# Causal scores from 32 partitions, masked keys first on POOL, logits in the output's bank, and the normalised rows turned one unit later

**Profiler page.** How to read it: one execution, slowest core, us unless ns; L and a number is a source line. 1 busy time by engine, 2 the same in 40 slices (tenths; PEclk the granted TensorE clock), 3 DMA queues, 4 the chain that set the end, 5 groups by cost and what they waited for, 6 DMA issues and landing times.

```text
span 1919.1 us, 37648 instructions
## 1 busy us (share of the span) xinstructions
PE 1690.0 (88%) x14488; PEld 1479.9 (77%) x14488; DVE 1214.1 (63%) x2597; ACT 873.5 (46%) x1594; POOL 539.2 (28%) x752
## 2 busy tenths in 40 slices
PE   4889889889883399999689999899999999999995
PEld 3778778778783388888578888788878888788884
DVE  3678678678783766666454665655666555666465
ACT  3454445445541433343244555544555445555353
POOL 0244344345353444445411111111011111210101
PEclk9999899999996699999889999999999999999997
DMA  3121121121210222222200000000000000000000
GB/s 100 31 88 38 58 84 40 57 84 45 68 58 28 93 70 69 68 67 70 64 12 12 12 12 23 23 23 23 12 23 12 23 23 12 23 12 1 12 12 22
DMA packets 56603, 77.00 MB, mean 40 GB/s; under 512 B 6990, under 2 KB 47567, under 8 KB 56304
## 3 DMA queue, kind: packets, MB, share of 16 engines
q1 hardware_dynamic: 46592, 48.13, 8.4%
q0 software_dynamic: 9840, 26.48, 3.9%
HBM read 48.12 MB, written 27.47 MB: 39 GB/s over the span
## 4 chain that ended last, share of the span: by engine, by line
PE 55%; DVE 5%; ACT 4%; issue 1%; POOL 0%; DMA 0%; ACTq 0%; DVEq 0%; POOLq 0%
PE c_ps_s L89 3%; PE c_ps_t L1873 3%; PE c_ps_s L91 3%; PE c_ps_s L90 3%; PE c_ps_t L1874 3%; PE c_ps_t L1878 3%; PE c_ps_t L1772 3%; ACT c_prob L1688 3%; DVE c_nmax L1932 2%; PE c_ps_o L1785 2%; PE c_ps_o L1790 2%; PE c_ps_o L1786 2%; PE b_ps_y L91 2%; PE b_ps_y L90 2%; PE b_ps_y L89 2%; PE b_ps_h L90 2%
## 5 line engine op out<-in xcount | busy, mean ns | idle before, releaser
L1928 DVE TENSOR_TENSOR c_ptl<-c_ps_t,c_pth 128x512 f16<-128x512 f32 (+3 forms) x160 | 93.5, 605 | 118.3 <-ACT c_pth L1683 117.4
L1683 ACT ACTIVATE c_pth<-c_ps_t 128x512 f16<-128x512 f32 (+3 forms) x160 | 81.0, 534 | 168.7 <-PE c_ps_t L1772 168.7
L2034 DVE TENSOR_TENSOR c_hl<-c_sq,c_hh 128x512 fp32r<-128x512 f32 x128 | 88.5, 692 | 86.5 <-ACT c_hh L1737 85.5
L1631 POOL TENSOR_TENSOR c_ve<-c_mv,g_eps 128x1 f32<-128x1 f32 x64 | 13.5, 211 | 442.3 <-DVE c_mv L2001 442.3
L1785 PE MATMUL c_ps_o<-c_vh,c_pth 128*128 128x256 f16 x544 | 128.6, 275 | 9.9 <-ACT c_pth L1683 9.0
L1688 ACT ACTIVATE c_prob<-c_ps_s,c_nmax 128x128 f32<-128x128 f32 (+7 forms) x64 | 74.6, 1166 | 124.5 <-DVE c_nmax L1932 124.5
L1786 PE MATMUL c_ps_o<-c_vl,c_pth 128*128 128x256 f16 x544 | 127.9, 273 | 0.0
L89 PE MATMUL c_ps_s<-c_xh,c_eh 128*128 128x512 f32 (+3 forms) x320 | 121.8, 381 | 6.5 <-DVE c_el L1949 6.5
L1932 DVE TENSOR_REDUCE c_nmax<-c_ps_s 128x1 f32<-128x128 f32 (+7 forms) x64 | 82.3, 1286 | 62.9 <-PE c_ps_s L1767 62.9
L91 PE MATMUL c_ps_s<-c_xh,c_el 128*128 128x512 f32 (+3 forms) x320 | 117.2, 366 | 0.0
L877 DVE TENSOR_TENSOR a_ptl<-a_ps_t,a_pth 128x512 f16<-128x512 f32 x160 | 103.2, 685 | 21.7 <-ACT a_pth L476 20.6
(11 more groups left out here) (358 smaller groups left out, 6072.7 us busy)
## 6 DMA issues: line engine op xcount, KB each, us to landing
b_xin<-routed SPq DMA_DIRECT2D x72, 129.0 KB, 2.1
a_raw<-in_xT_dram SPq DMA_DIRECT2D x32, 256.0 KB, 3.1
a_rows<-in_x_dram SPq DMA_DIRECT2D x16, 512.0 KB, 4.4
raw_w<-in_mw_dram SPq DMA_DIRECT2D x16, 512.0 KB, 5.4
c_x<-x SPq DMA_DIRECT2D x16, 512.0 KB, 3.8
out_dram<-c_fin POOLq DMA_DIRECT2D x16, 512.0 KB, 3.4
s_table<-in_table_dram SPq DMA_DIRECT2D x1, 1312.5 KB, 5.8
x<-b_x,b_ids POOLq DMA_INDIRECT x72, 2.6
```

**Timings so far.**

| | before |
|---|---|
| median of three runs (lowest, highest) | 1924.71 us (1921.4, 1925.7) |
| the profiled execution: its own time, its span | 1920.92 us, 1919.1 us |
| mean granted TensorE clock of the profiled execution | 0.949 |
| busy over the span: TensorE matmul, VectorE, ScalarE, POOL | 1690.0, 1214.1, 873.5, 539.2 us |
| chain that ended last: TensorE, VectorE, ScalarE | 55%, 5%, 4% |

**Task.**

```python
def _L0_attn_ref(hidden_states, Wq, Wk, Wv, Wo, W1, b1, W2, b2):
    initial = hidden_states[:, :CTX_LEN]
    remaining = hidden_states[:, CTX_LEN:]
    comp = jax.nn.relu(initial @ W1 + b1) @ W2 + b2
    comp = comp.reshape(B, POOL_OUT, CTX_LEN // POOL_OUT, D).mean(axis=2)
    remaining_out = _cross_attn(remaining, comp, Wq, Wk, Wv, Wo)
    initial_out = _causal_self_attn(initial, Wq, Wk, Wv, Wo)
    return jnp.concatenate([initial_out, remaining_out], axis=1)
...
x = _layernorm(x + _L0_attn_ref(x, ...), axis=-1)
...
logits = jnp.einsum('bsd,de->bse', x, Wg) + bg
top1 = jnp.argmax(probs, axis=-1)
```

**Modification.**

- Causal scores: the keys are masked to two heads in a block of 32 partitions (constant `pair`), not to four heads in a block of 64 (`head`); there are two copies of the keys instead of four. A matmul of the causal scores contracts over 32 partitions. Tile 0 has twelve matmuls of 256 columns a unit where it had six of 512; tile 1 keeps six of 512. Heads are met in another order.
- POOL makes the masked low keys (`kml`) first in its iteration, not behind the normalisation and the split.
- Logits, counts and totals (`LG`, `PF`, `TOT`) lie in the bank of the output (`ps_o`), no longer in that of the maxima (`ps_m`). The gate's matmuls come behind the projections, right ahead of the output, and behind the wait for VectorE's last read of the output; the wait for VectorE's reads of logits and counts moves there from the transpose of the maxima. VectorE reads them behind the output of the unit.
- The normalised rows are turned four units behind, not three, and the logits made five behind; the loops have one iteration more. The turned rows use the buffer of the iteration, so that both parts are always copied in one instruction.

```diff
 def turned_pieces(n):
-    pieces = [(i, tile_of(n - lag)) for i, lag in ((0, 3), (1, 1)) if tile_of(n - lag) is not None]
-    if len(pieces) == 2 and (pieces[0][1] - pieces[1][1]) % 2 == 0:
-        return [pieces]
-    return [[piece] for piece in pieces]
+    return [(i, tile_of(n - lag)) for i, lag in ((0, 4), (1, 1)) if tile_of(n - lag) is not None]
...
-        kih, kil = sb("kih", [P, KC, 4, CTX], F32R), sb("kil", [P, KC, 4, CTX], F32R)
+        kih, kil = sb("kih", [P, KC, 2, CTX], F32R), sb("kil", [P, KC, 2, CTX], F32R)
...
-        LG = ps_m[:, 128:192].rearrange("p (j a e) -> p j a e", j=4, a=2)
-        PF = ps_m[:, 192:224]
-        TOT = ps_m[:, 224:232]
-        PROJ = ps_m[:, 232:488]
+        LG = ps_o[:, 272:336].rearrange("p (j a e) -> p j a e", j=4, a=2)
+        PF = ps_o[:, 336:368]
+        TOT = ps_o[:, 368:376]
+        PROJ = ps_m[:, 128:384]
...
-                for n in range(0, UNITS + 5):
+                for n in range(0, UNITS + 6):
+                    job = job_at(n - 1)
+                    if job and job[0] == "compressed":
+                        b = job[1]
+                        pool.wait_ge(kcl_done, b + 1)
+                        pool.tensor_tensor(kml[:, :, :, :],
...
                     K = split_at(n)
                     if K is not None:
                         split_x(K)
-                    job = job_at(n - 1)
-                    if job and job[0] == "compressed":
...
                     if what == "keys":
                         act.wait_ge(ki_ready, b + 1)
-                        for a in range(4):
-                            ins = act.activation(kih[:, :, a, :], ps[:, :].rearrange("p (c k) -> p c k", c=KC), ACT.Copy, scale=c["head"][:, a:a + 1])
+                        for a in range(2):
+                            ins = act.activation(kih[:, :, a, :], ps[:, :].rearrange("p (c k) -> p c k", c=KC), ACT.Copy, scale=c["pair"][:, a:a + 1])
...
+                        parts = [((v - 2) // 2, (v - 2) % 2, slice(0, 512))] if own else [
+                            (m, v, slice(256 * m, 256 * m + 256)) for m in range(KC)]
+                        for m, s, at in parts:
+                            for nth, (qq, kk) in enumerate(((qh[0], kih), (qh[0], kil), (ql[0], kih))):
+                                for i in range(2):
+                                    rr = slice(64 * s + 32 * i, 64 * s + 32 * i + 32)
+                                    pe.matmul(out[:, 512 * i + at.start:512 * i + at.stop], qq[rr, m, q], kk[rr, m, :, keys],
+                                              start=nth == 0 and at.start == 0, stop=nth == 2, skip_group_check=True)
...
                 def turn_rows(n):
-                    t1, t3 = tile_of(n - 1), tile_of(n - 3)
+                    t1, t3 = tile_of(n - 1), tile_of(n - 4)
...
                         pe.wait_ge(max_done, u + 1)
                         if u == 0:
                             projected("values", 0, 0)
-                        routed_read(n - 1)
                         pe.transpose(MT, mx[u % 2][:, :], c["ident"][:, :]).then_inc(mt_ready, 1)
...
                     if n + 2 < UNITS:
                         scores(n + 2)
-                    g = group_done(n, 5)
-                    t = tile_of(n - 4)
-                    if (g is not None or t is not None) and not 0 <= u < UNITS:
+                    turn_rows(n)
+                    if job_at(n):
...
+                        project(*job_at(n))
+                    t = tile_of(n - 2)
+                    if t is not None:
+                        pe.wait_ge(xol_done, split[1, t])
+                        for kk in range(KC):
+                            ins = mm_split(pe, PROJ, xoh[(n - 1) % 2][:, 1, kk, :], xol[(n - 1) % 2][:, 1, kk, :], wo[0][:, kk, :], wo[1][:, kk, :],
+                                           kk == 0, kk == KC - 1)
+                        ins.then_inc(wo_ready, 1)
+                    g = group_done(n, 6)
+                    t = tile_of(n - 5)
...
+                    if n >= 0:
+                        need(pe, o_done, min(n, UNITS))
                         routed_read(n - 1)
                     if t is not None:
...
                         for kk in range(KC):
-                            pe.matmul(LG[:, t % 4, :, :].rearrange("p a e -> p (a e)"), xoh[t % 2][:, 0, kk, :], c["wg"][:, kk, :],
+                            pe.matmul(LG[:, t % 4, :, :].rearrange("p a e -> p (a e)"), xoh[(n - 1) % 2][:, 0, kk, :], c["wg"][:, kk, :],
...
+                    g = group_done(n, 5)
+                    if g is not None:
+                        dve.wait_ge(lg_ready, 4 * g + 4)
+                        dve.wait_ge(pv_ready, min(n + 1, UNITS))
+                        dve.tensor_tensor(lga[:, :, :], LG[:, :, 0, :], c["bg"][:, :].unsqueeze(1).broadcast_to([P, 4, EXPERTS]), ADD
+                                          ).then_inc(lga_done, 1)
...
+    k["pair"] = ((p // HD % 2)[:, None] == np.arange(2)[None, :]) * 1.0
```

More of the change, by code:

```diff
@@ L154, in unit_heads @@
     if v < 2:
-        return [8 * v + j for j in range(8)]
+        return [8 * m + 4 * v + 2 * i + a for i in range(2) for m in range(KC) for a in range(2)]
     if v < U0:
-        m, s = divmod(v - 2, 2)
-        return [8 * m + 4 * i + 2 * s + a for i in range(2) for a in range(2)]
+        return [4 * (v - 2) + j for j in range(4)]
     return [8 * m + 4 * i + a for i in range(2) for m in range(KC) for a in range(4)]
@@ L176, in turned_pieces @@
 def turned_pieces(n):
-    pieces = [(i, tile_of(n - lag)) for i, lag in ((0, 3), (1, 1)) if tile_of(n - lag) is not None]
-    if len(pieces) == 2 and (pieces[0][1] - pieces[1][1]) % 2 == 0:
-        return [pieces]
-    return [[piece] for piece in pieces]
+    return [(i, tile_of(n - lag)) for i, lag in ((0, 4), (1, 1)) if tile_of(n - lag) is not None]
 def turned_counts():
     counts, done = {}, 0
-    for n in range(UNITS + 5):
-        for pieces in turned_pieces(n):
+    for n in range(UNITS + 6):
+        if turned_pieces(n):
             done += 1
-            counts.update(dict.fromkeys(pieces, done))
+            counts.update(dict.fromkeys(turned_pieces(n), done))
     return counts
@@ L338, in _ @@
                 split_x(1)
-                for n in range(0, UNITS + 5):
+                for n in range(0, UNITS + 6):
[4 more added lines that the diff above has]
+                        pool.tensor_tensor(kml[:, :, :, :],
+                                           kcl[:, :, :].unsqueeze(2).broadcast_to([P, KC, 4, POOL]),
+                                           c["head"][:, :].unsqueeze(1).unsqueeze(3).broadcast_to([P, KC, 4, POOL]),
+                                           MUL).then_inc(kml_done, 1)
                     t = tile_of(n - 2)
@@ L464, in _ @@
                 split_x(1)
-                for n in range(-1, UNITS + 5):
+                for n in range(-1, UNITS + 6):
                     u = n + 1
@@ L484, in _ @@
                         act.activation(lex[:, :, :], ld[:, :, :], ACT.Exp).then_inc(ex_done, 1)
[L485 to L490, removed]
+                    pieces = turned_pieces(n)
+                    for i, tile in pieces:
+                        act.wait_ge((xt_ready, ot_ready)[i], tile + 1)
+                    if pieces:
                         own = slice(pieces[0][0], pieces[-1][0] + 1)
-                        act.activation(xoh[pieces[0][1] % 2][:, own, :, :].rearrange("p i c q -> p i (c q)"), TURNED[:, own, :], ACT.Copy
+                        act.activation(xoh[n % 2][:, own, :, :].rearrange("p i c q -> p i (c q)"), TURNED[:, own, :], ACT.Copy
                                        ).then_inc(xoh_done, 1)
@@ L578, in scores @@
                         projected("queries", b, 0)
-                    heads, keys = unit_shape(v)
                     if v < U0:
[L581 to L588, removed]
+                        own = 0 if v < 2 else 1
+                        q, keys = slice(P * own, P * own + P), slice(0, CTX if own else P)
+                        parts = [((v - 2) // 2, (v - 2) % 2, slice(0, 512))] if own else [
[6 more added lines that the diff above has]
+                                              start=nth == 0 and at.start == 0, stop=nth == 2, skip_group_check=True)
+                        for i in range(2):
+                            o_, masked = out[:, 512 * i:512 * i + 512], c["causal"][:, :]
+                            if own:
+                                o_ = o_.rearrange("p (h k) -> p h k", h=2)[:, :, P:CTX]
+                                masked = masked[:, 0:2 * P].rearrange("p (h k) -> p h k", h=2)
+                            ins = pe.matmul(o_, c["ident_r"][:, :], masked, start=False, stop=True, skip_group_check=True)
                     else:
@@ L596, in scores @@
                             projected("queries", b, k)
[L597 to L616, removed]
+                        for m in range(KC):
```

(120 more changed lines are left out.)

**Predicted.** TensorE was taken to bound layer 0's attention, about 45 to 620 us. Waits of 55.7 us go, 5 and 2 us are added, net 48 us; a sixth returns, leaving about 40 us: 1884 us, between 1862 and 1908 us.

**Outcome.** New time over old: 0.9602, so faster.

The changed kernel takes 1847.92 us (median of 4 runs, 1845.68 to 1849.1) where the kernel before takes 1924.78 us in the same comparison: a ratio of 0.9602, 95% interval 0.9586 to 0.9619, or 76.9 us less. I had forecast 1884 us, between 1862 and 1908 us.

A forecast was written before the change was run, and what follows sets the result against it.

The forecast's parts named there:

- Waits priced by their idle time alone: TensorE's waits in layer 0's attention: named idle times of 26.2, 14.5, 8.0 and 7.0 us come off, together 55.7 us.
- 7 us of added work: TensorE in the attention: 5 us for tile 0's narrower matmuls and perhaps 2 us for one more drained iteration.
- a sixth for new waits: Attention: with VectorE at three quarters already, a sixth of the net 48 us returns as other waits, leaving about 40 us.
- Two of four key copies a batch go, but not from the path.: Key copies in each attention batch: dropping two of four was claimed to take nothing off the path.
- 26.2 us for POOL's rows: TensorE's 31 waits before turning POOL's normalised rows: one unit later gives POOL about 7 us more, so 26.2 us vanishes.
- 14.5 us for the masked low keys: TensorE's four waits for POOL's masked low keys: POOL makes them first, so 14.5 us comes off the path.
- 15 us for moving the reads of logits and counts: Waits before the transpose of the maxima for VectorE's reads, 8.0 and 7.0 us: moved to the unit's end, they go.
- One more drained iteration costs 2 us: End of the attention's pipeline: one more drained iteration adds perhaps 2 us.
- 5 us for twelve narrow matmuls in tile 0: Tile 0's scores: twelve matmuls of 256 columns for six of 512 add 0.66 us a unit, 5 us in eight units.
- The strongest way to a slower kernel: Gate and output behind VectorE's read of previous output: 0.8 us in 80 units, 64 us, about 1940 us; slower 0.07.

**Why the prediction was wrong in size.**

The way was right, the size half: about 40 us were forecast, 76.9 us came, and 1847.92 us lies below the 1862 to 1908 us given. The main cause of the gain is that TensorE, which bounds the attention, no longer waits for POOL's normalised rows: with only the turn (the transposes) of those rows (and the routing behind it) put back to three units, the kernel took 1896.7 us against 1847.92 us, 48.8 us of the 76.9. The masked low keys made first on POOL are worth 20.7 us (1868.62 us with them late again), and two key copies instead of four 16.0 us (1863.95 us with four). Each of these is the cost of undoing one part of the finished change. With all three undone and the rest of the change left in, the kernel was back at 1927.8 us, 1.0018 times the kernel before (interval 0.9993 to 1.0042).

The prediction's steps, one by one:

- **Waits priced by their idle time alone.** This is the step that failed most. The prediction added up waits (55.7 us), took off 7 us of added work and a sixth for new waits. TensorE's idle time up to the expert stage fell by 49.4 us, near that sum, but partly by luck: waits behind the key copies, which it had not counted, gave 8.1 us (9.8 to 1.7 us), where the reads of logits and counts gave at most some 6 of their 15 us. TensorE's busy time fell as well, from 502.5 to 479.6 us, where the prediction had some 5 us more of it. Each part undone alone brought busy time back for the same matmuls: 6.6 us with the masked low keys late, 6.8 us with four key copies, 14.2 us with the rows turned three units behind. Beside the waits, the clock changed. In the kernel before, the granted clock fell to 0.50 (1.2 GHz) behind seven waits of about 3 us from 60 to 500 us, for 12 us of work in the longest stretch and 5 to 8 us in the others, and for about 3 us behind three waits of 1.5 to 1.7 us; after the change it was 1.00 from 60 to 500 us. With the masked low keys late again and their wait filled with unread matmuls, the kernel's own matmuls took 5.0 us less than without the fill, and the kernel 1864.86 us instead of 1868.62 us. So the clock takes a part; that it makes up all of the 22.9 us was argued from the windows, not shown. The Trainium skill, "TensorE: Matmul & The Clock Gate", section "HAM oscillation — how this bites in real kernels", describes this: waits between bursts of matmuls throttle the engine again, and the next burst starts cold. The trace agrees, with 3.00 us busy of every 3.00 at a clock of 0.50 from 210 to 219 us.
- **"Two of four key copies a batch go, but not from the path."** Wrong. ScalarE and VectorE were off the bounding engine, but VectorE made the copies ahead of its sum of the projected rows with the residual, and TensorE's next transpose waits for that sum because it writes the bank that the sum reads. The wait stood in the trace of before (9.8 us, three places, up to 3.4 us, all put down to that sum); I left it out because its name did not say "keys". Putting two idle copies back cost 16.0 us.
- **26.2 us for POOL's rows.** The mechanism was right, the term too small: undone alone, it cost 48.8 us, in the profiled execution 39.8 us of idle and 14.2 us of busy time up to the expert stage. In the kernel before the gate's matmuls and other waits stood ahead of that turn, and 26.2 us is what they left; with the gate behind the turn and the other waits gone, all of POOL's lateness shows (33.0 us named and 10.3 us in the drained end, behind the last output matmuls). How much of it each of them covered is not shown.
- **14.5 us for the masked low keys.** Right as idle time (13.4 us more idle with the keys late), too small by the 6.6 us of busy time that came with it.
- **15 us for moving the reads of logits and counts.** Wrong as a gain of its own. With the move and the narrower matmuls in and the three other parts undone, the kernel was no faster than before (1927.8 us), so the move gave at most some 6 us: the 1.3 us that the interval leaves for a gain, and the 4.9 us that the narrower matmuls cost. With the gate's matmuls behind the turn of the rows, TensorE waited there 13.7 us for VectorE's low probabilities; in the changed kernel that wait is 13.9 us, more than the 8 us that the prediction's sixth allowed for all new waits.
- **One more drained iteration costs 2 us.** Wrong in sign: from the last output matmuls to the first matmul of the experts it was 61.1 us before (586.9 to 648.0 us) and 54.0 us after (521.7 to 575.7 us), and 60.2 us (569.5 to 629.7 us) with the changed kernel's rows turned three units behind again. So the later turn brings the gain: in the drained end the projection behind it no longer stands still for POOL's newest row.
- **5 us for twelve narrow matmuls in tile 0.** Right: the groups of 256 columns took 10.8 us in six units after, 1.80 us a unit, against six times 0.198 us, or 1.19 us, before; in eight units 4.9 us.

The strongest way to a slower kernel, gate and output both standing behind VectorE's read of the previous output, did not come about: in the trace after, from 24 us to the expert stage, no wait of the gate or the output is put down to that read; named are 0.9 us in all ahead of the gate's logits and 0.6 us ahead of the output, for other things.

**What to carry to other kernels.**

Where TensorE sets the pace, a wait is worth more than its idle time if the granted clock falls behind it: look at the clock in short windows after each wait, here also of 1.5 us, and price the slow stretch too. A releaser names only the last link: ask what that instruction had to stand behind on its own engine, in program order, before calling an engine's work off the path. Waits that stand one behind the other are not terms of a sum, and work that stands ahead of a wait covers it until it is moved; undoing one part of the finished change shows what it carries there.

**What was unexpected of the hardware.**

A stretch at half clock costs less than half of its length: with the masked low keys late, four such stretches, in which TensorE works 5 to 9 us each, go with 6.6 us more of busy time in all. One reason is in the trace: not all matmuls feel the clock. The timeline of the kernel before shows output matmuls of 17 columns, the first of each five, two in a row at a clock of 1.00 (202.75 us on) and two at 0.50 (212.13 us on):

```profile
202.75 0.17 PE L768 MATMUL a_ps_o<-a_vi,a_pth 128*128 128x17 bf16 x1
...
202.87 0.17 PE L768 MATMUL a_ps_o<-a_vi,a_pth 128*128 128x17 bf16 x1
...
212.13 0.17 PE L768 MATMUL a_ps_o<-a_vi,a_pth 128*128 128x17 bf16 x1
...
212.26 0.17 PE L768 MATMUL a_ps_o<-a_vi,a_pth 128*128 128x17 bf16 x1
```

Five take 0.12 us at full clock and 0.13 us at half. Projections of 256 columns, in contrast, start every 0.12 us at full clock (200.70, 200.82, 200.94 us) and every 0.21 us at half (580.37, 580.59, 580.80 us, at a clock of 0.50). The Trainium skill, "TensorE: Matmul & The Clock Gate", section "Wait — 56ns, not 53.3ns?", says that starts are never closer than about 25 ns however few the columns; the trace agrees, with 0.12 us for five.

The first product of each causal unit over 32 partitions is slower than the next two, 514 ns in the mean against 405, where over 64 partitions all three had about 391 (groups by form of the changed kernel, 45 to 545 us):

```profile
L583 PE MATMUL a_ps_s<-a_kih,a_qh 32*128 32x512 f32 x30 | 7.8, 514 | 0.0
L583 PE MATMUL a_ps_s<-a_kih,a_ql 32*128 32x512 f32 x30 | 6.2, 405 | 0.0
L583 PE MATMUL a_ps_s<-a_kil,a_qh 32*128 32x512 f32 x30 | 6.2, 405 | 0.0
```

The selection matmuls just ahead of them work on 64 partitions. The Trainium skill, "TensorEngine Tiling (Array Packing)", section "Key Properties", states that a change of tiling mode drains TensorE. The trace agrees with that, with about 0.1 us at each such change (1.6 us in 15 units); no run here isolates it.
